# Per-token quantisation of a mixer by transposing whole tiles on TensorE, with two scalings moved from ScalarE to GpSimd

### What does this kernel compute?

```python
def bitlinear(x, W, act_bits=8):                 # used four times in the mixer
    ws = jnp.mean(jnp.abs(W)) + EPS
    Wq = jnp.clip(jnp.round(W / ws), -1.0, 1.0) * ws
    s = Qb / jnp.clip(jnp.max(jnp.abs(x), axis=-1, keepdims=True), EPS, None)   # one scale per token
    xq = jnp.clip(jnp.round(x * s), -Qb - 1.0, Qb) / s
    return jnp.einsum('btd,od->bto', xq, Wq)

def attn(x):                                     # x is 8 x 256 x 512, inner is 1024
    xp = bitlinear(rmsnorm(x, norm_w), input_proj_w)
    xc = depthwise_conv1d(xp, conv_w, conv_b, 2)[:, :T]          # 4 taps
    dt = jnp.clip(jax.nn.softplus(bitlinear(xc, dt_proj_w)), 0.001, 1.0)
    bc = bitlinear(xc, x_proj_w)
    b_t, c_t = jnp.clip(bc[..., :inner], -5, 5), jnp.clip(bc[..., inner:], -5, 5)
    alpha = jnp.exp(jnp.clip(dt * A, -10.0, 0.0))
    prefix = jnp.cumprod(alpha, axis=1)
    hseq = prefix * jnp.cumsum(dt * b_t / shifted(prefix), axis=1)
    y = jax.nn.silu(jnp.nan_to_num(hseq * jnp.tanh(c_t)))
    return x + bitlinear(y, out_proj_w)

x = layernorm(x + attn(x))
x = layernorm(x + wkv(x, ctx))                   # a scan over the 256 tokens
h = gelu(ternary_linear(x, W1, b1))              # 512 -> 2048
x = layernorm(x + fp4_activation(ternary_linear(h, W2, b2)))
```

### What does the change do?

For the convolution's output and for the mixer's y, each half of 128 tokens is now transposed as a whole (8 transposes, 128x1024 in PSUM). VectorE takes the maximum of a row and derives the scale; ScalarE scales and rounds while it copies out; TensorE transposes back and ScalarE copies to BF16. One PSUM buffer `two` of 1024 columns serves all of this, the input's transposes and `mixer_out`. The first tap is on GpSimd; ScalarE writes the high part of the hidden tile in one operation and GpSimd scales the tile before it subtracts. The lists of all engines are rearranged.

```diff
@@ GpSimd
 def conv(b, half):
+    for m in range(4 * half, 4 * half + 4):
+        ...
+        g.tensor_scalar(xc[:, m], xp[:, m, 0:T], pcol("cw", TAPS * m), pcol("cb", m), ALU.mult, ALU.add).then_inc(tap0_done.sem, 1)
     g.tensor_tensor(xc[:, c], xc[:, c], z[:, c], ALU.add).then_inc(tap1_done.sem, 1)
 def hidden_low(b, q):
+    g.tensor_scalar(h[:, o], h[:, o], hscale, 0.0, ALU.mult, ALU.add).then_inc(hs2_done.sem, 1)
     g.tensor_tensor(hl[:, o], h[:, o], hh[:, o], ALU.subtract).then_inc(hl_done.sem, 1)
 def body(b):
     ...
     at(hidden_low, b - 1, 3)
     at(conv, b + 2, 0)
+    at(state, b + 1, 0)
     at(conv, b + 2, 1)
     at(hidden_low, b - 1, 4)
     at(hidden_low, b - 1, 5)
     at(hidden_low, b - 1, 6)
+    at(state, b + 1, 1)
     at(hidden_low, b - 1, 7)
     at(mixer_rsqrt, b)
-    at(state, b + 1, 0)
     at(values, b)
-    at(state, b + 1, 1)
@@ ScalarE
+def conv_rounded(b, i):
+    wait(act, m2_done, b, 3 * i + 3)
+    s.activation(xc[:, :, i * P:(i + 1) * P], two_k, ACT.Identity, scale=s2[:, i:i + 1], bias=rnd[:, 0:1]).then_inc(cf_done.sem, 1)
+def conv_channels(b, i):
+    wait(act, conv_full, b, 3 + i)
+    s.activation(xq[:, :, i * P:(i + 1) * P], two_k, ACT.Identity, bias=rnd[:, 1:2]).then_inc(xq_done.sem, 1)
+def y_rounded(b, i): ...      # the same for y
+def y_channels(b, i): ...
@@ VectorE
-    t.tensor_reduce(am[:, half], xc[...], axis=AX.X, op=ALU.max, apply_absolute_value=True)
-def conv_scales(b): ...       # maximum, scale, four scaled identities
-def conv_quantised(b): ...    # two multiplications by a row, two roundings
+def conv_scales(b, i):
+    wait(dve, conv_full, b, 1 + i)
+    t.tensor_reduce(m, two[:], axis=AX.X, op=ALU.max, apply_absolute_value=True).then_inc(m2_done.sem, 1)
+    t.tensor_scalar(r, m, EPS, 1.0 / QMAX8, ALU.max, ALU.mult).then_inc(m2_done.sem, 1)
+    t.reciprocal(q, r).then_inc(m2_done.sem, 1)
     # y_maximum, y_scales and y_quantised likewise become y_scales(b, i)
 def body(b):
     ...
+    at(largest, b + 1, 0)
+    at(prefix, b + 1, 0)
+    at(finite, b + 1, 0)
     at(projected, b + 2)
+    at(largest, b + 1, 1)
+    at(prefix, b + 1, 1)
+    at(finite, b + 1, 1)
     at(mixer_out, b)
     at(conv, b + 2, 0)
     at(mixer_norm, b)
     at(ffn_out, b - 1)
+    at(conv, b + 2, 1)
+    at(conv_scales, b + 2, 0)
+    at(conv_scales, b + 2, 1)
     at(wkv, b)
     at(product_out, b + 2, DT_OUT, 0)
     at(product_out, b + 2, DT_OUT, 1)
@@ TensorE
+def conv_tokens(b, i):        # i = 1 waits for cf_done, 1
+    for k in range(KI):
+        last = t.transpose(two[:, k * P:(k + 1) * P], xc[:, k, i * P:(i + 1) * P], ident[:])
+    last.then_inc(conv_full.sem, 1)
+def conv_channels(b, i): ...  # waits for cf_done (i = 0) or xq_done, 1 (i = 1); transposes back into two
+def conv_rows(b): ...         # the scales as a row
 def body(b):
     ...
     at(ffn_last, b - 1)
     at(keys, b)
+    at(conv_tokens, b + 2, 0)
+    at(conv_tokens, b + 2, 1)
+    at(conv_channels, b + 2, 0)
+    at(conv_channels, b + 2, 1)
+    at(conv_rows, b + 2)
     at(products, b + 2, DT_OUT, 0)
     at(products, b + 2, DT_OUT, 1)
```

More of the change, by code:

```diff
@@ L145, in build @@
         u = tiles(area["u"], KI)
-        am = tiles(area["am"], 2)
+        yf = [ah[:, 4 * i:4 * i + 4] for i in range(TT)]
         v, ek, ekv = (tiles(area[n], KD) for n in ("v", "ek", "ekv"))
@@ L194, in build @@
         big = [ps(f"big{i}", [P, 2, T]) for i in range(NB)]
-        one = ps("one", [P, D])
-        two = ps("two", [P, D])
+        two = ps("two", [P, INNER])
+        two_k = two[:].rearrange("p (c t) -> p c t", c=KI)
         pair = [ps(f"pair{i}", [P, D]) for i in range(2)]
@@ L449, in x_scaled @@
                 wait(pool, xa_in, b)
-                wait(pool, onx_full, b - 1)
+                wait(pool, xi_done, b - 1)
                 g.tensor_tensor(xw, xa, norm_b[:].unsqueeze(1).broadcast_to([P, TT, D]), ALU.mult).then_inc(xw_done.sem, 1)
@@ L458, in conv @@
             def conv(b, half):
+                for m in range(4 * half, 4 * half + 4):
+                    if m % 2 == 0:
+                        wait_apart(pool, pool_held, xp_done, b, m // 2 + 1)
+                    if m == 0:
+                        wait_apart(pool, pool_held, xq_done, b - 1)
+                    g.tensor_scalar(xc[:, m], xp[:, m, 0:T], pcol("cw", TAPS * m), pcol("cb", m),
+                                    ALU.mult, ALU.add).then_inc(tap0_done.sem, 1)
                 c = slice(4 * half, 4 * half + 4)
@@ L481, in hidden_low @@
             def hidden_low(b, q):
-                wait(pool, hh_done, b, q + 1)
+                wait_apart(pool, pool_held, hh_done, b, q + 1)
                 o = slice(2 * (q % 2), 2 * (q % 2) + 2)
+                g.tensor_scalar(h[:, o], h[:, o], hscale, 0.0, ALU.mult, ALU.add).then_inc(hs2_done.sem, 1)
+                wait(pool, hs2_done, b, q + 1)
                 g.tensor_tensor(hl[:, o], h[:, o], hh[:, o], ALU.subtract).then_inc(hl_done.sem, 1)
@@ L531, in prologue @@
                 dt_b(1, 1)
+                state(1, 0)
+                state(1, 1)
                 mixer_rsqrt(0)
@@ L658, in conv_tap, with softplus_exp @@
                         wait(act, u_done, b - 1)
-                        wait(act, xq_done, b - 1)
-                    s.activation(xc[:, m], xp[:, m, 0:T], ACT.Identity, scale=pcol("cw", TAPS * m), bias=pcol("cb", m)).then_inc(tap0_done.sem, 1)
                     s.activation(z[:, m], xp[:, m, 1:1 + T], ACT.Identity, scale=pcol("cw", TAPS * m + 1)).then_inc(tapm_done.sem, 1)
+            def conv_rounded(b, i):
[3 more added lines that the diff above has]
+                wait(act, conv_full, b, 3 + i)
+                wait(act, big_full, b - 1)
+                s.activation(xq[:, :, i * P:(i + 1) * P], two_k, ACT.Identity, bias=rnd[:, 1:2]).then_inc(xq_done.sem, 1)
             def row_scales(b):
-                wait(act, qs_done, b)
+                if isinstance(b, int) and b == 0:
+                    act.wait_ge(inv_done.sem, order.index("x") + 1)
+                wait(act, conv_full, b, 5)
                 wait(act, big_read, b - 1)
-                s.activation(area["rdt"], one[:, T:2 * T], ACT.Identity, scale=ws["dt"]).then_inc(rb_done.sem, 1)
-                s.activation(area["rx"], one[:, T:2 * T], ACT.Identity, scale=ws["x"]).then_inc(rb_done.sem, 1)
-            def softplus(b, half):
+                s.activation(area["rdt"], two[:, 0:T], ACT.Identity, scale=ws["dt"]).then_inc(rb_done.sem, 1)
+                s.activation(area["rx"], two[:, 0:T], ACT.Identity, scale=ws["x"]).then_inc(rb_done.sem, 1)
+            def softplus_exp(b, half):
                 t = z[:, 4 * half:4 * half + 4]
@@ L696, in sum_abs @@
                 wait(act, pm_done, b - 1)
+                wait(act, yq_done, b - 1, half + 1)
                 s.activation(ah[:, c], u[:, c], ACT.Abs, scale=0.5).then_inc(ab_done.sem, 1)
@@ L702, in silu, with y_rounded, y_channels @@
                 s.activation(t, t, ACT.Silu).then_inc(sy_done.sem, 1)
+            def y_rounded(b, i):
+                wait(act, m3_done, b, 4 * i + 3)
+                s.activation(yf[i], two[:].rearrange("p (c t) -> p c t", c=KI // 2), ACT.Identity, scale=s3[:, i:i + 1], bias=rnd[:, 0:1])\
+                    .then_inc(yf_done.sem, 1)
+            def y_channels(b, i):
+                wait(act, y_full, b, 3 + i)
+                wait(act, y_full, b - 1)
+                s.activation(yq[:, :, i * P:(i + 1) * P], two_k, ACT.Identity, bias=rnd[:, 1:2]).then_inc(yq_done.sem, 1)
             def keys(b):
@@ L745, in gelu @@
                 o = 2 * (q % 2)
-                s.activation(h[:, o:o + 2], h[:, o:o + 2], ACT.Identity, scale=hscale).then_inc(hs2_done.sem, 1)
-                wait(act, hs2_done, b, q + 1)
-                s.activation(hh[:, o:o + 2], h[:, o:o + 2], ACT.Copy).then_inc(hh_done.sem, 1)
+                s.activation(hh[:, o:o + 2], h[:, o:o + 2], ACT.Identity, scale=hscale).then_inc(hh_done.sem, 1)
             def prologue():
@@ L760, in prologue @@
                 weight_sum("x")
+                conv_rounded(0, 0)
+                conv_rounded(0, 1)
+                conv_channels(0, 0)
+                conv_channels(0, 1)
+                row_scales(0)
                 weight("x", range(count["x"]))
-                row_scales(0)
                 x_squares(1)
@@ L776, in prologue @@
                 sum_abs(0, 1)
+                conv_rounded(1, 0)
+                conv_rounded(1, 1)
+                conv_channels(1, 0)
+                conv_channels(1, 1)
                 row_scales(1)
@@ L785, in prologue @@
                 alpha(1, 1)
+                y_rounded(0, 0)
+                y_rounded(0, 1)
+                y_channels(0, 0)
+                y_channels(0, 1)
                 x_transposed(2)
                 sum_abs(1, 0)
+                sum_abs(1, 1)
+                tanh(1)
                 conv_tap(2, 0)
@@ L790, in prologue @@
                 keys(0)
```

(188 more changed lines are left out.)

121 lines of the change are left out of this document (47 added, 74 removed).

### Where does the old version spend its time?

One profiled execution on the slowest core, in us unless ns is written; L12 is line 12 of the kernel. 1 busy time (PEld: TensorE's weight loads), 2 busy tenths in 40 slices (PEclk: granted clock), 3 DMA queues, 4 the chain that ended last, 5 costly groups with the idle time before them and its releaser, 6 DMA issues.

```text
span 1169.1 us, 11573 instructions
## 1 busy us (share of the span) xinstructions
PE 605.3 (52%) x3826; PEld 423.8 (36%) x3834; DVE 918.7 (79%) x1298; ACT 619.2 (53%) x886; POOL 335.8 (29%) x239
## 2 busy tenths in 40 slices
PE   0214430326146845784678358836873695492900
PEld 0103320214135623652465146514651573352500
DVE  1877789788999889988998899789988987715055
ACT  7796480380436636562756375627572745453633
POOL 1200012201423333332433342334244226131311
PEclk9856675668668977897789678867996798695955
DMA  9403240010002000200020002000100100104025
GB/s 364 194 0 144 91 144 0 1 54 1 0 1 73 1 0 19 72 1 18 1 72 2 18 1 72 0 18 0 54 0 18 35 20 18 55 1 180 1 102 203
DMA packets 18394, 59.82 MB, mean 51 GB/s; under 512 B 1712, under 2 KB 1712, under 8 KB 15280
## 3 DMA queue, kind: packets, MB, share of 16 engines
q1 hardware_dynamic: 18352, 59.29, 13.6%
HBM read 46.70 MB, written 12.58 MB: 51 GB/s over the span
## 4 chain that ended last, share of the span: by engine, by line
DVE 49%; PE 23%; issue 13%; ACT 9%; POOL 3%; DMA 1%; DVEq 0%; SPq 0%; ACTq 0%; POOLq 0%
PE big L1353 8%; DVE work L974 6%; PE pair L1467 4%; PE hid L1457 4%; DVE work L1021 3%; DVE work L1121 3%; DVE work L1042 3%; ACT work L597 3%; PE two L1416 2%; DVE work L1005 2%; DVE work L1055 2%; DVE work L1065 2%; DVE work L1027 2%; DVE work L1048 2%; DVE work L1129 2%
## 5 line engine op out<-in xcount | busy, mean ns | idle before, releaser
L485 POOL TENSOR_TENSOR work<-work 128x512 f16<-128x512 f32 x64 | 84.2, 1316 | 236.2 <-ACT work L748 236.2
L1353 PE MATMUL big<-work,w_dt 128*128 128x256 bf16 x512 | 91.0, 362 | 109.1 <-DVE work L1005 72.0
L1353 PE MATMUL big<-work,w_x 128*128 128x256 bf16 x1024 | 127.4, 287 | 8.7 <-issue 4.9
L1457 PE MATMUL hid<-work,w_late 128*128 128x256 f16 x1024 | 125.8, 278 | 3.7 <-DVE work L1155 2.8
L1467 PE MATMUL pair<-w_late,work 128*128 128x512 f16 x512 | 126.1, 394 | 3.1 <-POOL work L485 3.1
L1353 PEld LDWEIGHTS big<-work,w_x 128*128 128x128 fp8e4 x1024 | 105.8, 104 | 27.3 <-issue 10.2
L1353 PEld LDWEIGHTS big<-work,w_dt 128*128 128x128 fp8e4 x512 | 65.0, 129 | 137.1 <-issue 115.1
L1457 PEld LDWEIGHTS hid<-work,w_late 128*128 128x128 f16 x1024 | 101.6, 100 | 27.2 <-DVE work L1155 3.6
L974 DVE SCALAR_TENSOR_TENSOR work<-work,pk 128x256 f32<-128x256 f32 x128 | 99.0, 842 | 3.5 <-POOL work L463 3.5
L738 ACT ACTIVATE work<-hid,pk,sc 128x256 f32<-128x256 f32 x128 | 66.7, 556 | 43.5 <-PE hid L1457 43.5
L1467 PEld LDWEIGHTS pair<-w_late,work 128*128 128x128 f16 x512 | 51.9, 102 | 63.6 <-issue 14.4
(11 more groups left out here) (188 smaller groups left out, 1569.6 us busy)
## 6 DMA issues: line engine op xcount, KB each, us to landing
work<-x SPq DMA_DIRECT2D x16, 512.0 KB, 5.6
work<-w SPq DMA_DIRECT2D x8, 1024.0 KB, 4.9
work<-wx SPq DMA_DIRECT2D x7, 1024.0 KB, 24.0
w_late<-wdt SPq DMA_DIRECT2D x4, 1024.0 KB, 14.3
work<-ctxt SPq DMA_DIRECT2D x8, 512.0 KB, 4.1
x_dram<-work SPq DMA_DIRECT2D x8, 512.0 KB, 3.0
y_dram<-work SPq DMA_DIRECT2D x16, 256.0 KB, 2.0
work<-x_dram SPq DMA_DIRECT2D x8, 512.0 KB, 6.1
```

Of the source, the lines that this page charges most:

```text
L485: g.tensor_tensor(hl[:, o], h[:, o], hh[:, o], ALU.subtract).then_inc(hl_done.sem, 1)
L1353: last = t.matmul(big[use % NB][:, j], w[:, k, n0 + j * P:n0 + (j + 1) * P], rhs[:, k], start=(k == 0), stop=(k == kn - 1))
L1457: last = t.matmul(hid[i][:], w1v[:, k, m * P:(m + 1) * P], part_[:, k], start=(k == 0 and n == 0), stop=(k == KD - 1 and n == 1))
```

### What were the times without the change?

| view | value |
|---|---|
| profiled execution | 1171.03 us, span 1169.1 us |
| busy over the span | PE 52%, DVE 79%, ACT 53%, POOL 29% |
| granted TensorE clock, mean | 0.763 |
| one turn, by the chain that ended last (its piece `DVE work L1021` starts at 603.08 and again at 716.42 us) | 113.3 us |
| eight transposes of 128x128 f32 in that chain (`PE pair L1425 x8`) | 1.73 us |
| an ACT operation on 128x1024 f32 (`L697`) | 1.06 us |
| the whole-row maximum of 128x1024 on DVE (`L936`) | 1.21 us |
| the products with `w_dt`, per turn (91.0 us over 8 batches) | 11.4 us |

### What did the forecast say?

VectorE was taken to set the pace: 84 us of work plus 26 of waiting make a turn of 110 us, 3 less; over five turns about 13 us are won, giving 1158 us, between 1112 and 1208.

### Did it help?

New time over old: 0.9963, so close to no change.

The changed kernel takes 1165.07 us (median of 17 runs) beside 1170.08 us for the kernel before on the same chips: a ratio of 0.9963, 95% interval 0.9954 to 0.9973, or 5.0 us less.

What follows compares the result with a forecast made beforehand.

Steps and rivals of the forecast that it cites:

- VectorE's work: VectorE's busy time per turn: predicted to fall by about 17 us, from some 101 to 84.
- Most of it becomes waiting: VectorE's waits per turn: predicted at 26 us, where it waited some 12 before, so most relief is not won.
- the length of GpSimd's list: GpSimd between `projected` and `mixer_rsqrt`: predicted 26 to 28 us, against VectorE's 18 us of other work; VectorE waits 8.
- The other waits: VectorE's waits elsewhere per turn: some 11 us idle after the last tap, 4 for the y chain, 3 small.
- The other way out: GpSimd's scalar operations cost as much as two-operand ones: turn of 118 us, 1195 us in total; slower overall had chance 0.42.
- The serial sum itself: VectorE's waits behind the last tap (some 11 us) and for GpSimd's list (8 us) add up within one turn.

### Why was the prediction right in direction and too high in size?

**What happened.** The changed kernel has VectorE busy for 142 us less than before. With the token-by-token quantisations and the new lists alone, both scalings (the first convolution tap and the scaling of the feed-forward's hidden tile) back on ScalarE, it runs at 1141.85 us, 28 us less than before. The two scalings on GpSimd give 23 of those 28 us back: with both on GpSimd it runs at 1165.07. GpSimd's list between the input projection and the mixer's reciprocal root, for which VectorE's normalisation waits, grew until VectorE waited 11 us in every turn for what stands at its end. That is the main cause of the small gain of 5 us: the work was taken from the engine that set the pace, and the pace passed to a closed chain through GpSimd, TensorE and ScalarE.

**VectorE's work.** I forecast 84 us per turn, from 101. It is busy for 73.1 of 100 us between 400 and 900 us (the mean of the five stretches of 100), or 82 of 112.6. Right.

**Most of it becomes waiting.** I forecast waits of 26 us per turn where some 12 were; it is 30 (112.6 less 82). Right in kind: eight needless operations of together 4.8 us put into VectorE's wait left the five turns at 562.9 us, beside 563.1 without them.

**The step that failed: the length of GpSimd's list.** I put the stretch from `projected`, where VectorE reads the input projection out, to the mixer's reciprocal root at 26 to 28 us, VectorE's other work there at 18 and its wait at 8, and so came to a turn of 110 us, 3 less than before, and a gain of 13. (The sum was loose too: 113.3 less 110, over five turns, is 16 to 17.) From the end of the last `projected` (620.77 us) to the root (652.94) it is 32.2 us; VectorE arrives after 21.5 and waits 11. The other waits came to some 19 us where I had 18. The turn is 112.6 us, 1.0 less than before, and the gain is 5. Two rows of one turn of the changed kernel show what I left out on VectorE's side:

```profile
620.69 8.77 DVE L1089 TENSOR_TENSOR_SCAN work<-work 128x256 f32<-128x256 f32 x4
629.38 2.76 DVE L1096 TENSOR_TENSOR_SCAN work<-work,cst 128x256 f32<-128x256 f32 x4
```

The four scans of 128x256 in the first row took 8.77 us beside three GpSimd operations on 128x1024 that ran from 620.72 to 628.91; another four of the same scan took 2.46 us earlier in the turn, for nearly all of which GpSimd was idle. And GpSimd's own four taps took 5.11 us from 628.90 on, beside VectorE's scans and combined operations, where another four took 2.16. I had added durations as if the two engines did not touch. Of the 32.2 us, the slower taps are 3.0, the three GpSimd operations beside the scans 1.1 (8.15 in place of three times 2.35), and 2.5 are a pause in which GpSimd waits for a hidden tile that ScalarE can write only after TensorE has used an earlier one. Without these three it would be some 26 us by my estimate, the low end of my forecast. The Trainium skill (GPSIMD Engine Reference, § 1. Specifications) says that GpSimd's interfaces to SBUF are shared with VectorE, with contention when VectorE has two SBUF inputs. The trace agrees: 8.77 us against 2.46 for scans whose two inputs both lie in SBUF.

**The other way out.** I named as the strongest way to slower that GpSimd's scalar operations cost as much as its two-operand ones. The hidden scaling took 0.84 us against 1.28 for the subtraction on the same 128x512, so for it this did not come. The tap took 0.92 us in the mean for 128x256 (0.54 to 1.28), more than half of what the subtraction takes for twice the elements, so for the tap it did; the turn stayed far from the 118 us that I gave for that case.

**The serial sum itself.** That the chain at the turn's end and GpSimd's list add up was right: without seven of eight transposes back in each half of the convolution's tile, 3.5 us of work, the turn fell by 3.1 us; with GpSimd's two state steps put behind its hidden tiles by 3.4 us, with the tap alone back on ScalarE by 3.4. The states' 10 us brought VectorE's normalisation forward by 9.7, but they then ran beside VectorE's part of the chain, where the normalisation took 4.77 us in place of 1.00 and an operation of two numbers per partition 2.13 in place of 0.16; 3.9 were left behind the last tap.

**Outside the turns** I forecast nothing. The start is 2.2 us shorter and the run from the sixth to the last turn 1.9 us longer.

### What carries over to other kernels?

When the engine that sets the pace is relieved, lay out the next turn by the lists of the other engines, and count how long each list is between two steps that the relieved engine waits for; an engine that is busy for half of the time can be fully booked in that stretch. A scaling moved to an idle-looking engine is priced by what queues behind it there, not by that engine's busy share: here two scalings on an engine that had been busy for 29% of the run cost 23 us. And where GpSimd and VectorE work at the same time, take the durations from rows in which both run; work taken off one of them can come back as longer operations on the other.

### What did the runs show of the hardware?

GpSimd and VectorE slow one another by more than I had expected. Four VectorE scans of 128x256 took 8.77 us beside GpSimd operations and 2.46 without; a VectorE operation on 128x2 took 2.13 us beside one and 0.16 without; two normalisations of 128x512, with one tensor input each, took 4.77 us beside GpSimd operations and 1.00 without; four GpSimd operations with scalars took 5.11 us beside VectorE's two-input work and 2.16 beside `projected`, which reads one of its two inputs from PSUM. In the 128x2 case the slowed operation ended with GpSimd's, both at 644.9 us. VectorE's busy time holds such delays: with the same 1194 operations it was 776.8 us in the changed kernel and 813.5 with the first tap back on ScalarE.
